# The second feed-forward of a four-layer transformer chain: from every token through every expert to the experts' slots alone

## The edit

The second feed-forward no longer runs every token through every expert. GpSimd and VectorE write, per tile of tokens, a one-hot matrix of 128 tokens by 8 x 160 slots (960 columns on VectorE, 320 on GpSimd); TensorE multiplies the high and the low part of the normalized tokens with it and sums over the tiles, which leaves the 1,280 slots' inputs transposed in `xinT`. Each expert then runs on its 160 slots with plain float32 weights (no splitting into parts), its 160 output rows are copied out of PSUM and stored to a DRAM tensor by SyncE, and GpSimd fetches for each tile the two rows of each token with indirect DMAs. VectorE adds the two rows, with their gates as factors, to x ahead of each tile's normalization in the third attention. Four tiles are gathered before that attention's program begins on GpSimd, the other four inside it. The ranks of the tokens now come from 8 small products in place of a chain of VectorE additions and 2 products. The rows of the output bias are added as before. Cut to its core:

```diff
+        hot = [[w1r[2 * i][0], w1r[2 * i][1], w1r[2 * i + 1][0]] for i in range(2)]
+        xinT = hs[1][:].rearrange("p c n -> p (c n)")[:, 0:E8 * CAPACITY]
+        hT = [hs[0][:].rearrange("p c n -> p (c n)")[:, CH * CAPACITY * i:CH * CAPACITY * (i + 1)]
+              .rearrange("p (c n) -> p c n", n=CAPACITY) for i in range(2)]
+        y_sb = prob[0][:].rearrange("p (e n) -> p e n", n=2 * P)
+        REST = CAPACITY - P
+        gathered = [xe[i // 2][:, 2 * P * (i % 2):2 * P * (i % 2) + 2 * P] for i in range(4)]
+        y_dram = nc.dram_tensor("y_l1", [E8 * CAPACITY, P], F32)
+        L1_BANKS, L1_Y = ((3, 4), (0, 1)), (5, 2)
...
+            w1, w2 = A["L1_ffn_w1"], A["L1_ffn_w2"].rearrange("e (c f) h -> e f c h", f=P)
+            for e in range(E0):
+                sp.wait_ge(S["e_y"], STEP_L1 - E0 + e + 1)
+                expert(w1, w2, e, e)
+            for e in range(E8):
+                if e < E0:
+                    sp.wait_ge(S["s_y"], e + 1)
+                    expert(w1, w2, E0 + e, e)
+                rows = y_dram.ap()[CAPACITY * e:CAPACITY * e + CAPACITY, :]
+                sp.wait_ge(S["s_y_sb"], e + 1)
+                sp.dma_start(rows[0:P, :], y_sb[:, e, 0:P]).then_inc(S["y_stored"], 16)
+                sp.dma_start(rows[P:CAPACITY, :], y_sb[0:REST, e, P:2 * P]).then_inc(S["y_stored"], 16)
...
+                    if a == 2 and nn is not None and nn + 4 < TILES:
+                        pool.wait_ge(S["s_sum"], 2 * nn + 2)
+                        gather(nn + 4)
...
+            def one_hots():
+                first, end = PIECES[2]
+                pool.wait_ge(S["s_pos"], 1)
+                for t in range(TILES):
+                    if t >= 2:
+                        pool.wait_ge(S["s_disp"], t - 1)
+                    for e in range(first, end):
+                        col = CAPACITY * (e - first)
+                        last = pool.tensor_scalar(hot[t % 2][2][:, col:col + CAPACITY], iota_c[:], posm[:, t, e:e + 1], None, ALU.is_equal)
+                    last.then_inc(S["s_hot_pool"], 1)
+            def gather(t):
+                for n in range(2):
+                    pool.indirect_dma_start(out=gathered[t % 4][:, P * n:P * n + P], out_offset=None, in_=y_dram.ap()[:, :],
+                                            in_offset=bass.IndirectOffsetOnAxis(ap=row_i[:, n, t:t + 1], axis=0)
+                                            ).then_inc(S[f"gath{t % 4}"], 16)
...
+            one_hots()
+            pool.wait_ge(S["y_stored"], 16 * 2 * E8)
+            pool.wait_ge(S["s_row_i"], 1)
+            for t in range(4):
+                gather(t)
...
+            def slots_act(m):
+                tokens_T(m, 1)
+                gates(m, E8)
+                act.wait_ge(S["s_disp"], TILES)
+                for piece in (0, 2):
+                    first, end = PIECES[piece]
+                    copy(xinT[:, CAPACITY * first:CAPACITY * end], ps[:, piece, 0:CAPACITY * (end - first)]).then_inc(S["s_xin_act"], 1)
+                gates_T(m, E8)
+                for e in range(E8):
+                    if e >= 2:
+                        act.wait_ge(S["s_y"], e - 1)
+                    for c in range(CH):
+                        act.wait_ge(S["s_h"], CH * e + c // 2 * 2 + 2)
+                        part = CAPACITY * (c % 2)
+                        act.activation(hT[e % 2][:, c, :], ps[:, L1_BANKS[e % 2][c // 2], part:part + CAPACITY], ACT.Relu,
+                                       bias=bt[:, B1_L1 + CH * e + c:B1_L1 + CH * e + c + 1]).then_inc(S["s_h_sb"], 1)
...
+                pe.wait_ge(S["g_ln"], GATE_LINKS * GATE_L1 + SEL_LINK)
                 pe.matmul(bankA[:, 64:128], lhsT=tri[:], rhs=g_sel[:].rearrange("p t e -> p (t e)"), start=True, stop=False)
-                pe.matmul(bankA[:, 64:128], lhsT=ones[:], rhs=seen[:].rearrange("p t e -> p (t e)"), start=False, stop=True
-                          ).then_inc(S["g_rank"], 1)
+                for t in range(TILES - 1):
+                    later = TILES - 1 - t
+                    last = pe.matmul(bankA[:, 128 - E8 * later:128].rearrange("p (t e) -> p t e", e=E8), lhsT=ones[:],
+                                     rhs=g_sel[:, t:t + 1, :].broadcast_to([P, later, E8]), start=False, stop=(t == TILES - 2))
+                last.then_inc(S["g_rank"], 1)
...
+            def slots_pe(m, k):
+                turn_tokens(k + 1, 1)
+                pe.wait_ge(S["n_T_sb"], turned(m, 1))
+                router(xhT, slice(16, 24), E8)
+                rank()
+                pe.wait_ge(S["x_hi"], 2)
+                pe.wait_ge(S["x_lo"], 2)
+                for t in range(TILES):
+                    half, col = t // HALF, P * (t % HALF)
+                    pe.wait_ge(S["s_hot"], 2 * t + 2)
+                    pe.wait_ge(S["s_hot_pool"], t + 1)
+                    for part in range(2):
+                        for piece, (first, end) in enumerate(PIECES):
+                            n = CAPACITY * (end - first)
+                            last = pe.matmul(ps[:, piece, 0:n], lhsT=xr[half][part][:, col:col + P], rhs=hot[t % 2][piece][:, 0:n],
+                                             start=(t == 0 and part == 0), stop=(t == TILES - 1 and part == 1))
+                    last.then_inc(S["s_disp"], 1)
+                def slots_hidden(e):
+                    slot_w, banks = e % E0, L1_BANKS[e % 2]
+                    pe.wait_ge(S[f"in_w1_{slot_w}"], 16 * (LAYERS0 + e // E0 + 1))
+                    if e < 2:
+                        pe.wait_ge(S["s_xin_act"], 1 + e)
+                    if e == 1:
+                        pe.wait_ge(S["s_xin_dve"], 1)
+                    if e >= 2:
+                        pe.wait_ge(S["s_h_sb"], CH * (e - 1))
+                    for c in range(CH):
+                        part = CAPACITY * (c % 2)
+                        pe.matmul(ps[:, banks[c // 2], part:part + CAPACITY], lhsT=w1s[slot_w][:, P * c:P * c + P],
+                                  rhs=xinT[:, CAPACITY * e:CAPACITY * e + CAPACITY], start=True, stop=True).then_inc(S["s_h"], 1)
+                def slots_out(e):
+                    slot_w, bank = e % E0, L1_Y[e % 2]
+                    pe.wait_ge(S["s_h_sb"], CH * (e + 1))
+                    pe.wait_ge(S[f"in_w2_{slot_w}"], 16 * (LAYERS0 + e // E0 + 1))
+                    if e >= 2:
+                        pe.wait_ge(S["s_y_sb"], e - 1)
+                    for first, n in ((0, P), (P, REST)):
+                        for c in range(CH):
+                            last = pe.matmul(ps[0:n, bank, first:first + P], lhsT=hT[e % 2][:, c, first:first + n], rhs=w2s[slot_w][:, c, :],
+                                             start=(c == 0), stop=(c == CH - 1))
+                    last.then_inc(S["s_y"], 1)
+                slots_hidden(0)
+                for e in range(1, E8):
+                    slots_hidden(e)
+                    if e == 1:
+                        gates_T(m, E8)
+                    slots_out(e - 1)
+                    if e == 1:
+                        gated_bias(b2_l12[:, 0, :], range(2))
+                slots_out(E8 - 1)
+                pe.wait_ge(S["s_y_sb"], E8)
...
+                    if a == 2:
+                        tile = x[:, t, :]
+                        dve.wait_ge(S[f"gath{t % 4}"], 32 * (t // 4 + 1))
+                        for n in range(2):
+                            link(dve.scalar_tensor_tensor(out=tile, in0=gathered[t % 4][:, P * n:P * n + P], scalar=row_w[:, n, t:t + 1],
+                                                          in1=tile, op0=ALU.mult, op1=ALU.add), "s_sum", 2 * t + n + 1)
...
-                    link(dve.memset(seen[:, 0, :], 0.0), "n_aff", 1)
-                    for t in range(1, TILES):
-                        link(dve.tensor_tensor(seen[:, t, :], seen[:, t - 1, :], g_sel[:, t - 1, :], ALU.add), "n_aff", t + 1)
-                    dve.tensor_tensor(cb, ex, wide(total), ALU.mult).then_inc(S["g_rank"], 1)
-                    dve.wait_ge(S["g_rank"], 2)
-                    link(dve.tensor_scalar(key, bankA[:, 64:128].rearrange("p (t e) -> p t e", e=e), float(CAPACITY), None,
-                                           ALU.is_le), "n_aff", TILES + 1)
+                    chain(dve.tensor_tensor(cb, ex, wide(total), ALU.mult))
+                    pos = bankA[:, 64:128].rearrange("p (t e) -> p t e", e=e)
+                    dve.wait_ge(S["g_rank"], 1)
+                    dve.tensor_tensor(posm[:], pos, sel, ALU.mult).then_inc(S["s_pos"], 1)
+                    dve.scalar_tensor_tensor(out=slot[:], in0=pos, scalar=float(CAPACITY), in1=slot0[:, None, :].broadcast_to(full),
+                                             op0=ALU.min, op1=ALU.add).then_inc(S["s_slot"], 1)
+                    dve.tensor_scalar(key, pos, float(CAPACITY), None, ALU.is_le).then_inc(S["s_slot"], 1)
+                    dve.wait_ge(S["s_slot"], 2)
...
+            def slots_dve(m):
+                one_hots_dve()
```

(130 more changed lines are left out.)

## The computation

```python
def _moe_forward(x, gate_w, gate_b, w1, b1, w2, b2):      # L1_ffn; S = 1024, E = 8, TOP_K = 2
    C = int(CAP_FACTOR * S / E)                           # 160
    xf = x.reshape(S, d)
    logits = xf @ gate_w + gate_b
    probs = jax.nn.softmax(logits, axis=1)
    topk_p, topk_i = jax.lax.top_k(probs, TOP_K)
    topk_pn = topk_p / jnp.sum(topk_p, axis=1, keepdims=True)
    ...
    rank = jnp.cumsum(mask.astype(jnp.int32), axis=0)
    slot = jnp.where(mask & (rank <= C), rank - 1, C)
    ...
    xin = x_pad[idx]                                      # (E, C, d): the tokens in the slots
    h = jax.nn.relu(jnp.einsum('ecd,edh->ech', xin, w1) + b1[:, None, :])
    out = jnp.einsum('ech,ehd->ecd', h, w2) + b2[:, None, :]
    ...
    out = out * jnp.where(valid, tok_w, 0.0)[:, :, None]
    final = jnp.zeros((S + 1, d), xf.dtype).at[idx.reshape(-1)].add(out.reshape(-1, d))[:S]

x = x + _L0_xattn_ref(...); x = x + _L0_ffn_ref(...)      # 4 layers of 4 experts
x = x + _L1_xattn_ref(...); x = x + _L1_ffn_ref(_layernorm(x), ...)
x = x + _L2_xattn_ref(_layernorm(x), ...); x = x + _L2_ffn_ref(_layernorm(x), ...)   # 8 experts, no capacity
x = x + _L3_xattn_ref(...); x = x + _L3_ffn_ref(...)
```

## The kernel as it stood

| | |
|---|---|
| timed runs, median (range) | 873.43 us (871.29 to 876.5) |
| profiled execution: time, span | 870.72 us, 868.8 us |
| busy over the span | TensorE 788.6 us (91%), VectorE 432.5 (50%), ScalarE 412.5 (47%), GpSimd 264.5 (30%) |
| 394 to 411 us: normalized tokens, gates, first steps of the second feed-forward | TensorE busy 15.42 of 17.00 us, granted clock 1.00 |
| 411 to 503 us: the other steps of it | TensorE busy 92.00 of 92.00 us, VectorE 17.41, GpSimd 11.27, granted clock 0.98 |
| 512 to 556 us: the third attention | TensorE busy 37.20 of 44.00 us, VectorE 33.75, ScalarE 28.55, GpSimd 16.84 |
| chain that ended last, by engine | TensorE 71%, VectorE 16%, issue 5%, ScalarE 5%, GpSimd 2% |

### One profiled run, no edit

The page is one execution under the profiler, slowest core; times in us unless marked ns, Lnnn a source line. Parts: engine busy times, 40 slices in busy tenths (PEclk is TensorE's granted clock), DMA queues, the critical chain, the costliest instruction groups (busy, mean ns, idle before and its releaser), DMA issues.

```text
span 868.8 us, 18429 instructions
## 1 busy us (share of the span) xinstructions
PE 788.6 (91%) x7012; PEld 647.6 (75%) x7012; DVE 432.5 (50%) x1189; ACT 412.5 (47%) x797; POOL 264.5 (30%) x384
## 2 busy tenths in 40 slices
PE   6996799999999998989999998889999798888887
PEld 4665689888888896667999976569999466666656
DVE  2676436544645544663211167552121688767654
ACT  3563455546555534654453536434444166635431
POOL 7524244444444332320011043220110434132120
PEclk9899799999999999989999999789999899989999
DMA  6300001102003000000011100001110000000000
GB/s 141 116 2 2 1 1 49 50 1 74 24 25 97 1 25 26 2 2 1 25 48 48 49 25 2 2 1 37 36 48 25 1 2 2 3 2 2 2 2 25
DMA packets 33108, 22.22 MB, mean 26 GB/s; under 512 B 5867, under 2 KB 28815, under 8 KB 33039
## 3 DMA queue, kind: packets, MB, share of 16 engines
q1 hardware_dynamic: 32688, 20.72, 8.6%
q0 software_dynamic: 272, 0.53, 0.3%
q10 hardware_dynamic: 78, 0.01, 0.0%
HBM read 20.73 MB, written 0.52 MB: 24 GB/s over the span
## 4 chain that ended last, share of the span: by engine, by line
PE 71%; DVE 16%; issue 5%; ACT 5%; POOL 2%; DVEq 0%; POOLq 0%; ACTq 0%
PE ps L1116 25%; PE ps L1104 7%; PE ps L1105 6%; PE ps L1106 6%; PE ps L962 5%; PE ps L798 4%; PE ps L927 4%; DVE smax L1330 3%; DVE xh L1397 3%; DVE prob L1312 2%; PE ps L892 2%; PE ps L1062 2%; DVE xn L1301 2%; PE ps L1092 1%; PE ps L945 1%
## 5 line engine op out<-in xcount | busy, mean ns | idle before, releaser
L706 ACT ACTIVATE hs<-ps,lay_b 128x512 f32<-128x512 f32 x256 | 171.4, 689 | 154.3 <-PE ps L1106 153.6
L1116 PEld LDWEIGHTS ps<-w2s,hs 128*128 128x128 f32 x2048 | 237.0, 192 | 9.3 <-issue 3.4
L1116 PE MATMUL ps<-w2s,hs 128*128 128x128 f32 x2048 | 240.0, 276 | 0.0
L1104 PE MATMUL ps<-xr_hi,w1r_hi 128*128 128x512 f32 x256 | 108.7, 425 | 3.7 <-DVE w1r_lo L1556 2.6
L1496 DVE SCALAR_TENSOR_TENSOR x<-ps,comb,x 128x128 f32<-128x128 f32 x128 | 36.0, 345 | 144.2 <-PE ps L1116 143.3
L1105 PE MATMUL ps<-xr_lo,w1r_hi 128*128 128x512 f32 x256 | 101.8, 398 | 0.0
L1106 PE MATMUL ps<-xr_hi,w1r_lo 128*128 128x512 f32 x256 | 101.6, 397 | 0.0
L381 POOL TENSOR_TENSOR ve<-mv,epow 128x1 f32<-128x1 f32 (+1 forms) x58 | 11.3, 194 | 237.0 <-DVE mv L1295 119.8
L798 PE MATMUL ps<-ones 128*128 128x256 f32 x214 | 69.9, 457 | 13.8 <-issue 7.6
L1496 DVE SCALAR_TENSOR_TENSOR cur<-ps,comb,cur 128x128 f32<-128x128 f32 x128 | 36.0, 344 | 83.4 <-PE ps L1116 78.3
L524 ACT ACTIVATE probT<-ps 128x512 f32<-128x512 f32 x96 | 57.7, 604 | 27.8 <-PE ps L945 27.3
(11 more groups left out here) (204 smaller groups left out, 1136.4 us busy)
## 6 DMA issues: line engine op xcount, KB each, us to landing
w1s<-in_L_ffn_w_dram SPq DMA_DIRECT2D x24, 256.0 KB, 2.8
w2s<-in_L_ffn_w_dram SPq DMA_DIRECT2D x24, 256.0 KB, 3.1
w1s<-in_L_ffn_W_dram SPq DMA_DIRECT2D x8, 256.0 KB, 2.7
w2s<-in_L_ffn_W_dram SPq DMA_DIRECT2D x8, 256.0 KB, 3.0
ctx_tok<-in_ctx_dram SPq DMA_DIRECT2D x1, 512.0 KB, 4.3
x<-in_x_dram SPq DMA_DIRECT2D x1, 512.0 KB, 4.7
cacheV<-in_ctx_dram POOLq DMA_DIRECT2D x1, 512.0 KB, 6.0
out_dram<-x SPq DMA_DIRECT2D x2, 256.0 KB, 2.7
```

The costliest lines, as they stand in the source:

```text
L706: act.activation(hs[parity][:, c, :], hid[c], func, bias=lay_b1[:, col + c:col + c + 1]).then_inc(S["e_h_sb"], 1)
L1104: pe.matmul(hid[c], lhsT=w[0][:, cols], rhs=hi[:], start=True, stop=False)
L1116: last = pe.matmul(ps[:, 4 + parity, k * P:(k + 1) * P], lhsT=hs[parity][:, c, k * P:(k + 1) * P], rhs=w2s[slot][:, c, :], start=(c == 0), ...
```

## Forecast, written ahead of the run

The prediction took TensorE to bound the second feed-forward: 69 us removed minus 37.5 given back is 31.5, and 33 with fillers and weight splitting gone, so 840 us, range 824 to 856.

## On the chip

New time over old: 0.9645, so faster.

The changed kernel takes 840.51 us (median of 4 runs, 837.12 to 842.68), the kernel before, run beside it, 872.36 us (868.66 to 876.5): a ratio of 0.9645, 95% interval 0.9603 to 0.9687. The profiled span went from 868.8 to 838.9 us.

A forecast was written before the change was run, and what follows sets the result against it.

The forecast's parts named there:

- 69: Second feed-forward: TensorE products fall from 101 us to 32 us, 69 us less.
- 23.2 us for the slots: Experts on TensorE: hidden products, 32 of 160 columns, 8.9 us; 64 output products, 14.3 us.
- 9.2 for the dispatch: Dispatch on TensorE: 8 tiles, two parts, 1,280 columns, at 0.23 us per 512-column fp32r product, 9.2 us.
- Gates that no longer run under TensorE's steps, 7 us: Ahead of dispatch: gates formerly ran under TensorE's steps and now hold it up, about 7 us.
- One-hots that alternate with GpSimd's share, 4 us beyond the dispatch: Dispatch: VectorE's 960 columns a tile take 9.2 us, as long as dispatch; alternating with GpSimd's share may add 4 us.
- Clock after idle, 3 us: TensorE after idle: a product took 0.72 instead of 0.23 us; longer idle should cost some 3 us.
- Store, fetch, and eight gathers ahead of the first tile, 13 us: Before the third attention: two landings near 2.7 us, and eight gathers issued before GpSimd serves the first tile, 13 us.
- 5 us of lost overlap of the attention's start: Third attention, first statistics to first maximum: this start partly ran under the last step before, 5 us.
- Two more VectorE passes per tile in the attention, 5.5 us: Third attention: two added VectorE passes a tile, each priced like the statistics' 0.31 us, with their waits, 5.5 us.
- The other side: Slow indirect gathers, 4 us of GpSimd each, 16 on the path: 48 us more than assumed, 888 us; slower 0.04.

## Looking back

### Why the prediction was right

The prediction was 840 us, 824 to 856; 840.51 was measured. The main cause was named: the second feed-forward was bound by TensorE, and the change takes some 64 us of that work away, of which about half comes back as gates, one-hots and gathers that no product of TensorE covers. Two runs show it. With every slot product issued twice, the kernel took 867.69 us, 0.9944 of the kernel before, and the first maximum of the third attention came 25.3 us later, the time of the added products. In the kernel before, with one of the three hidden products left out of the second feed-forward, the step went from 6.30 to 5.40 us and the kernel to 0.9806 of its time. So both forms are priced by TensorE's time: 16 steps of 6.3 us, 101 us, before; 25.3 us (8 times 1.28 + 1.88) for the slots, and 11.3 us (8 times 1.41) for a dispatch that TensorE alone would set, after (the dispatch figure is an estimate, from one tile's products at full clock). About 64 us were removed. The prediction had put 69: 23.2 us for the slots and 9.2 for the dispatch.

Point by point, what was to be given back:

- *Gates that no longer run under TensorE's steps, 7 us:* right. They take 7.5 us, from 398.5 to 406.0, half of that (402.3 to 406.0) the products of the ranks and the wait for them.
- *One-hots that alternate with GpSimd's share, 4 us beyond the dispatch:* too small. The dispatch stretch is 18.9 us, 7.6 more than TensorE's own 11.3. The prediction priced VectorE's 960 columns, 9.2 us, which the trace confirms (16 operations near 0.66 us, 10.6 us). It had no price for GpSimd's 320: 16 operations, 16.2 us, and these set the pace. They took 0.68 us each where they began beside no one-hot of VectorE, and 1.28 to 1.63 us where they did. With half of them moved to VectorE the stretch from the first one-hot to the end of the dispatch went from 18.5 to 16.7 us only: the others took 1.47 us each, and the first two tiles' products ran at the lower clock.
- *Clock after idle, 3 us:* about right as far as it can be read. The 16 router products took 3.29 us (1.94 before), and the first tile's dispatch 2.49 us in place of 1.41, together 2.4 us; the 14 products of the ranks took 2.91 us. All of this lies inside the other stretches as they are measured here, so nothing is added for it below. Nor is it fixed: in the trace of the kernel with one-hots moved to VectorE the router products took 1.97 us. The granted clock of that window, 395 to 406 us, was 0.53, nearly all of it the lower level of 1.2 GHz; in the 14 us ahead of it TensorE had been busy for 11.1 and the clock 1.00, and in the window itself it was busy for 6.9 of 11.
- *Store, fetch, and eight gathers ahead of the first tile, 13 us, and 5 us of lost overlap of the attention's start:* right in sum. From the last expert product to the first maximum it takes 23.3 us (454.9 to 478.2). Before, it took 6.3: the last two steps' output products, in the line below this list, ended at 506.2, and the maximum came at 512.5. So 17.0 us are new where 18 were forecast. Leaving out the gathers splits it: the 23.3 us became 11.3, so 12 us are gathers. Their latency is not the point: a gather lands 2.7 us after its issue, but GpSimd issues one every 1.25 us (0.95 and 0.30), and eight stand ahead of the first variance, four more between the next ones.
- *Two more VectorE passes per tile in the attention, 5.5 us:* the reason holds for most of it. The loop went from 40.3 to 45.1 us, 4.8 more. Without gathers, the additions kept, it took 43.8 at a granted clock of 0.96: the five steps with additions were 3.5 us longer in all than before, and the two without them as long as before. So some 3.5 us are the additions with their waits, and 1.3 the gathers, the clock (0.89 in the changed kernel, 1.00 before) or both, which no run separates. With the additions left out and the gathers kept, the loop still took 44.8 us: three steps were 0.5 to 0.95 us shorter, and one at a granted clock of 0.55 took most of the gain back.

The last output products of the kernel before, in its timeline:

```profile
498.88 7.30 PE L1116 MATMUL ps<-w2s,hs 128*128 128x128 f32 x64
```

The sum, from the end of the second attention to the first maximum of the third: before, 118 us (394.5 to 512.5), of which 101 are the steps, 6.3 the way from the last product to that maximum, and 10.7 turning tokens, router, fillers and bias products. After, 84.5 us (393.7 to 478.2): 4.8 for turning and router, 7.5 gates, 18.9 dispatch, 25.3 products of the experts, 4.7 bias products and first evictions beside them, 23.3 to the maximum. So 64.4 us of products and 1.2 us of the rest are gone, and 7.5, 7.6 and 17.0 are new: 33.5 us less. The loop's 4.8 take that to 28.7, and the spans differ by 29.9; by the interval of the ratio the gain is 27 to 35 us.

That the forecast fell within 1 us of the measured time is partly luck. The removed work had been put 4.6 us too high and the one-hots 3.6 too low; the clock's 3 us, which lie inside the measured stretches, and 1 us each too many for the way to the maximum and for the loop made up for some 5 us of that. So these stretches give 28.7 us where 33 were forecast. Another 0.8 us of the difference of the spans lie ahead of them, where the second attention ended earlier; the medians of the runs differ by 32, and what the medians have beyond the traced executions is put down to no stage here.

The other side, gathers of 4 us each on GpSimd, did not occur: the 16 gathers took 0.95 us of GpSimd each (median).

### What to carry to other kernels

Price a removal of work by the stage that it acts in: where TensorE is busy for 92 of 92 us, each product taken away is worth its full time, and only what then stands uncovered (gates, one-hots, a round trip) has to be set against it. When two engines share the making of an operand, price both, and with the other at work: a share of a quarter of the columns on GpSimd took 16.2 us and set the pace, while VectorE made three quarters in 10.6. Issuing counts as work of the issuing engine: eight gathers at 1.25 us delayed the first tile by more than a gather's 2.7 us of latency.

### What the runs showed of the hardware that was not expected

One GpSimd comparison of 128x160 took from 0.68 to 1.63 us in the same loop. The eight that began while VectorE was writing one-hots took 1.28 to 1.63 us, the eight that began in between 0.68 to 0.69. The mean was 1.03 us with VectorE at work for 10.6 of 18.9 us, and 1.47 us where VectorE wrote more of the one-hots and was at work for 9.26 of 10.20 us; VectorE's one-hots, which read two operands from on-chip memory, stayed near 0.65 us in both. The Trainium skill, in "GPSIMD Engine Reference", section Specifications, says that GpSimd's interfaces to that memory are shared with VectorE, with contention when a VectorE instruction has two inputs there. The trace agrees, and adds which side pays: in these one-hots GpSimd. In the third attention it was VectorE: two of its additions, which also read two operands there and began while a 1.05 us multiplication ran on GpSimd, took 0.86 us each, in place of 0.35 in later steps without one.

TensorE's granted clock fell to 0.63 (501 to 513 us), mostly the lower of its levels, 1.2 GHz, in the kernel whose TensorE had been kept busy ahead of the attention, at 1.00 (2.4 GHz) from 454 to 477 us. In the 12 us ahead of that window TensorE was busy for 10.04 of 11.90 us, in the window for 10.79 of 11.60. The changed kernel, not filled, had 0.67 from 490 to 502 us of the same attention. The kernel without additions had 0.55 for 12 us of its attention, after 9.11 busy of 11.00 us at 1.00. The kernel before had 1.00 all through the same attention. So filling the wait ahead did not keep the clock in the loop behind it, and a gain of some tenths of a microsecond per step can be lost to one such stretch; what brings the fall where it comes, no run here shows.
